# Another order of steps within a round, in four phases of a 12-sublayer kernel

**Profiler page.** How to read it: one execution, slowest core, us unless ns; L and a number is a source line. 1 busy time by engine, 2 the same in 40 slices (tenths; PEclk the granted TensorE clock), 3 DMA queues, 4 the chain that set the end, 5 groups by cost and what they waited for, 6 DMA issues and landing times. The chain is left out here.

```text
span 5592.5 us, 106980 instructions
## 1 busy us (share of the span) xinstructions
PE 4447.9 (80%) x37817; PEld 2766.0 (49%) x37817; DVE 3833.8 (69%) x10127; ACT 2404.4 (43%) x4553; POOL 1741.3 (31%) x2312
## 2 busy tenths in 40 slices
PE   5799999688860976778866488888566999788999
PEld 3122222366430874456644244444444777566777
DVE  7688888576867435877788477776686555585554
ACT  3488778511530124441122266666222444223444
POOL 3455444211447000111144344442343110362110
PEclk9799999889985567658877699999787999888999
DMA  1222221000341643110000223331000000000000
GB/s 55 50 55 51 44 52 38 1 2 6 134 156 38 157 104 74 39 33 2 1 0 0 38 56 56 56 60 34 21 0 1 1 0 0 1 1 5 9 8 10
DMA packets 211466, 202.43 MB, mean 36 GB/s; under 512 B 26195, under 2 KB 189263, under 8 KB 210431
## 3 DMA queue, kind: packets, MB, share of 16 engines
q1 hardware_dynamic: 211071, 197.26, 15.2%
HBM read 118.95 MB, written 72.88 MB: 34 GB/s over the span
## 5 line engine op out<-in xcount | busy, mean ns | idle before, releaser
L556 DVE TENSOR_REDUCE rotary_maxima<-rotary_ps_s 128x1 f32<-128x512 f32 x1024 | 644.4, 683 | 124.9 <-PE rotary_ps_s L722 122.6
L797 ACT ACTIVATE rotary_probs<-rotary_ps_s 128x512 f32<-128x512 f32 x1024 | 552.4, 597 | 134.4 <-PE rotary_ps_s L736 131.8
L2232 DVE SCALAR_TENSOR_TENSOR x<-moe_ps_out,moe_weights,x 128x128 f32 (+1 forms) x1024 | 286.0, 344 | 463.1 <-PE moe_ps_out L2273 435.2
L553 DVE CUSTOM_DVE_ANT_0 alibi_masked<-alibi_ps_s,alibi_added_mask 128x128 f32<-128x128 f32 (+3 forms) x1024 | 450.0, 487 | 212.9 <-PE alibi_ps_s L722 201.9
L2273 PEld LDWEIGHTS moe_ps_out<-w_last_moe_w,moe_hidden 128*128 128x128 f32 x4096 | 495.3, 192 | 109.0 <-issue 81.3
L2322 ACT ACTIVATE moe_hidden<-moe_ps_hidden,w_last_moe_b 128x512 f32<-128x512 f32 x512 | 345.4, 687 | 363.4 <-PE moe_ps_hidden L2260 351.7
L2273 PE MATMUL moe_ps_out<-w_last_moe_w,moe_hidden 128*128 128x128 f32 x4096 | 500.6, 275 | 0.0
L2260 PE MATMUL moe_ps_hidden<-moe_z,w_last_moe_w 128*128 128x512 f32 x1024 | 491.7, 603 | 0.0
L797 ACT ACTIVATE alibi_probs<-alibi_ps_s 128x512 f32<-128x512 f32 (+3 forms) x1024 | 394.3, 440 | 203.8 <-PE alibi_ps_s L744 198.5
L722 PE MATMUL rotary_ps_s<-rotary_k_stack,rotary_q_stack 64*128 64x512 bf16 x1024 | 252.3, 405 | 49.5 <-DMA rotary_k_stack<-rotary_parts 24.5
L221 POOL TENSOR_TENSOR moe_rstd<-moe_meanvar,eps 128x4 f32<-128x4 f32 x64 | 12.7, 199 | 872.8 <-DVE moe_meanvar L194 872.8
(11 more groups left out here) (496 smaller groups left out, 10440.8 us busy)
## 6 DMA issues: line engine op xcount, KB each, us to landing
rotary_parts<-rotary_part SPq DMA_DIRECT2D x96, 128.0 KB, 2.2
rotary_q_stack<-rotary_parts SPq DMA_DIRECT2D x192, 64.0 KB
rotary_k_stack<-rotary_parts SPq DMA_DIRECT2D x192, 64.0 KB
convolve_bands<-in_filters SPq DMA_DIRECT2D x192, 64.0 KB, 2.5
alibi_parts<-alibi_part SPq DMA_DIRECT2D x96, 128.0 KB, 2.3
alibi_q_stack<-alibi_parts SPq DMA_DIRECT2D x192, 64.0 KB
alibi_k_stack<-alibi_parts SPq DMA_DIRECT2D x192, 64.0 KB
delta_kq<-convolved SPq DMA_DIRECT2D x16, 512.0 KB, 3.6
```

The source lines that it names most:

```text
L553: v.tensor_tensor_reduce(masked[u % 4][:, 0:keys_of(blk)], scores, added_mask[:, T - keys_of(blk):], 1.0, -3e38, ALU.add, ALU.max, to).the ...
L556: v.tensor_reduce(to, scores, AXIS.X, ALU.max).then_inc(s.max_made, 1)
L797: nc.scalar.activation(probs[u % 8][:, 0:T - lo], ps_s2[(j - 2 + u) % 3][:, 0:T - lo], ACT.Exp).then_inc(s.exp_made, 1)
L2232: v.scalar_tensor_tensor(xb, ps_out[e % 2][:, b:b + 1, :], weights[par][:, b, e:e + 1], xb, ALU.mult, ALU.add).then_inc(s.added, 1)
```

**Timings so far.**

| what | before |
|---|---|
| median of 3 runs | 5602.02 us |
| the profiled execution: its own time, its span | 5594.32 us, 5592.5 us |
| TensorE busy, granted clock | 4447.9 us (80%), 0.856 |
| VectorE busy | 3833.8 us (69%) |
| ScalarE busy | 2404.4 us (43%) |
| GpSimd busy | 1741.3 us (31%) |
| delta output: first and last residual sum | 2221.8 to 2536.1 us |
| Fp4: first sum of the first phase, last sum of the second | 2831.1 to 4278.6 us |
| linear attention: first and last residual sum | 4867.0 to 5055.0 us |

**Reference program.**

```python
def fp4_linear(x, w):                 # blocks of 16: scale = max|x| / 6, values rounded to the Fp4 grid
    return einsum('bsk,nk->bsn', fp4_quant_dequant(x), fp4_quant_dequant(w))
h = silu(fp4_linear(n, w_gate)) * fp4_linear(n, w_up)      # 128 -> 352, n is the normalised x
x = x + 0.5 * fp4_linear(h, w_down)                        # 352 -> 128

# end of the delta attention: statistics of five sources, a gate, their mix
gate_in = concat([n, _stats(short), _stats(long_), _stats(wide), _stats(delta_out), _stats(v)], -1)
p = softmax((gelu(gate_in @ g1_w.T + g1_b) @ g2_w.T + g2_b) / exp(log_temp))
o = w_ctx[0]*short + w_ctx[1]*long_ + w_ctx[2]*wide + w_ctx[3]*delta_out + w_val*v   # weights from p
o = o * rsqrt(mean(o * o) + 1e-05) * onorm_w;  x = x + o @ o_w.T

# linear attention
q, k = elu(n @ qk_w + qk_b) + 1
z = 1 / (q . mean(k) + 1e-06);  kv = rope(k)^T n;  x = x + (rope(q) kv) * z + conv3(n)
```

**Change tried.** No instruction is added or removed within a sequence's work. The lists are put in another order, some lags grow by one, and in the delta output three steps are cut in two: the statistics (those of the convolved sources apart from the rest), the gates (the logits less their maximum apart from the rest) and the mixes (the sum of squares apart from the rest).

```diff
 # delta output, VectorE
-            def statistics(i, par):
+            def statistics_y(i, par):
                 ...
                 stat.did(v.tensor_reduce(to(0, 3, 0), y..., AXIS.X, ALU.add))
                 stat.did(v.tensor_reduce(to(0, 3, 2), y..., AXIS.X, ALU.max, apply_absolute_value=True))
+
+            def statistics(i, par):
                 dve.wait_ge(s.turned_read, 2 * i + 2)
                 ...
-            def gates(i, par):
+            def shifted_logits(i, par):
                 dve.wait_ge(s.logits_done, i + 1)
                 ...
                 gate.did(v.tensor_tensor(flat5(logits), flat5(logits), spread(top), ALU.subtract))
+
+            def gates(i, par):
                 dve.wait_ge(s.exp_made, i + 1)
                 ...
+            def mix_sums(i, par):
                 dve.wait_ge(s.mix_squared, i + 1)
                 mix.then(v.tensor_reduce(ssm[:], square_m..., AXIS.X, ALU.add))
-            pipelined(dve, k.seqs, [(2, statistics), (4, scale_mix), (3, gates), (3, mixes), (4, add)])
+            pipelined(dve, k.seqs, [(2, statistics_y), (4, scale_mix), (3, shifted_logits), (2, statistics), (3, gates), (3, mixes), (4, add),
+                                    (3, mix_sums)])
 # delta output, ScalarE
-            pipelined(act, k.seqs, [(2, squares), (2, hiddens), (3, exponentials), (4, output), (3, mix_squares), (2, gelus), (1, keep_turned)])
+            pipelined(act, k.seqs, [(2, squares), (3, exponentials), (2, hiddens), (4, output), (3, mix_squares), (2, gelus), (1, keep_turned)])
 # Fp4 feed-forward: VectorE, GpSimd, TensorE, ScalarE
             pipelined(dve, k.seqs, [
-                (0, on(dve, norm.dve_statistics)), (2, lambda i, par: hidden_values(i, par, (0, 1))),
-                (0, on(dve, quantise_n)), (2, lambda i, par: hidden_values(i, par, (2, 3))),
-                (2, quantise_hidden), (3, add)])
+                (3, lambda i, par: hidden_values(i, par, (0, 1))), (0, on(dve, norm.dve_statistics)),
+                (3, lambda i, par: hidden_values(i, par, (2, 3))), (1, on(dve, quantise_n)), (3, quantise_hidden), (4, add)])
-            pipelined(pool, k.seqs, [(0, on(pool, norm.pool)), (0, shifts), (3, finish_hidden), (0, finish_n)])
+            pipelined(pool, k.seqs, [(4, finish_hidden), (1, finish_n), (0, on(pool, norm.pool)), (0, shifts)])
-            pipelined(pe, k.seqs, [(2, gate_up), (3, down), (1, on(pe, norm.pe))])
+            pipelined(pe, k.seqs, [(3, gate_up), (4, down), (2, on(pe, norm.pe))])
-            pipelined(act, k.seqs, [(2, lambda i, par: gate(i, par, (0, 1))), (0, normalise), (2, lambda i, par: gate(i, par, (2, 3))),
-                                    (3, copy_hidden), (1, on(act, norm.act))])
+            pipelined(act, k.seqs, [(3, lambda i, par: gate(i, par, (0, 1))), (3, lambda i, par: gate(i, par, (2, 3))),
+                                    (4, copy_hidden), (2, on(act, norm.act)), (0, normalise)])
 # linear attention: VectorE, TensorE, ScalarE
-            unrolled(seqs, [(0, lambda i: norm.dve_statistics(dve, i, i % 4)), (3, mask), (3, inverse_sums), (2, features),
+            unrolled(seqs, [(0, lambda i: norm.dve_statistics(dve, i, i % 4)), (2, features), (3, mask), (3, inverse_sums),
                             (4, add), (0, lambda i: norm.dve_normalise(dve, i, i % 4))])
-            unrolled(seqs, [(3, sums), (2, features), (4, transpose_q), (4, local), (1, lambda i: norm.pe(pe, i, i % 4)), (4, output)])
+            unrolled(seqs, [(1, lambda i: norm.pe(pe, i, i % 4)), (3, sums), (4, transpose_q), (4, local), (4, output), (1, features)])
-            unrolled(seqs, [(3, keep_mean), (2, exponentials), (4, copy_q), (1, lambda i: norm.act(act, i, i % 4))])
+            unrolled(seqs, [(2, exponentials), (1, lambda i: norm.act(act, i, i % 4)), (3, keep_mean), (4, copy_q)])
```

More of the change, by code:

```diff
@@ L1747, in _, with to @@
             mix = Chain(dve, s.mix_steps, 10)
-            def statistics(i, par):
-                y, both = y_of(i), dv[par]
-                flat_y = y.rearrange("p b f (h e) -> p (b f h) e", e=DH)
-                flat_d = both[:].rearrange("p b f (h e) -> p (b f h) e", e=DH)
+            def to(lo, hi, n):
+                return stats[:, :, lo:hi, n, :]
+            def statistics_y(i, par):
+                y = y_of(i)
                 stat.start(i)
@@ L1757, in statistics @@
                 at_least(dve, s.rms_made, i)
-                def to(lo, hi, n):
-                    return stats[:, :, lo:hi, n, :]
                 stat.did(v.tensor_reduce(to(0, 3, 0), y.rearrange("p b f (h e) -> p b f h e", e=DH), AXIS.X, ALU.add))
                 stat.did(v.tensor_reduce(to(0, 3, 2), y.rearrange("p b f (h e) -> p b f h e", e=DH), AXIS.X, ALU.max, apply_absolute_value=True))
+            def statistics(i, par):
+                both = dv[par]
                 dve.wait_ge(s.turned_read, 2 * i + 2)
@@ L1772, in statistics @@
                 stat.then(v.tensor_scalar(means[:, :, 1, :], means[:, :, 1, :], 1.0 / DH, 1e-8, ALU.mult, ALU.max))
-            def gates(i, par):
+            flat = lambda t: t[:].rearrange("p b h f -> p b (h f)")
+            rows5 = lambda t: t[:].unsqueeze(1).broadcast_to([P, BLK, GH * 5])
+            spread = lambda t: t[:].rearrange("p b h -> p (b h)").unsqueeze(2).broadcast_to([P, BLK * GH, 5])
+            flat5 = lambda t: t[:].rearrange("p b h f -> p (b h) f")
+            def shifted_logits(i, par):
                 dve.wait_ge(s.logits_done, i + 1)
                 gate.start(i)
[L1778 to L1781, removed]
                 gate.then(v.tensor_tensor(flat(logits), ps_logits[:], rows5(inv_temp), ALU.mult))
```

**Effect.** Change in run time: -0.79%.

The changed kernel takes 5556.38 us, the median of four runs (5549.14 to 5560.66), against 5602.73 us for the kernel before beside it: a ratio of 0.9921 (95% interval 0.9901 to 0.9942). The forecast had the direction right and the size about double: -90 us forecast, -46 us measured.

A forecast was written before the change was run, and what follows sets the result against it. VectorE, running its steps in order and stopping at requests only just made, was taken to set the round in all three stages. Terms -92 + 15 - 19 = -96 us, softened to -90, gave 5512 us, range 5450 to 5585.

The forecast's parts named there:

- -92 for Fp4: Fp4 feed-forward, run twice: normalising one round ahead keeps 3.4 us a round, 109 us over 32 rounds, less about 17 us.
- +15 for the delta output: Delta output: 1.98 us exponentials wait goes, new logits wait of some 3.5 us comes; about +1 us a round, +15 us.
- -19 for the linear attention: Linear attention: the 4.07 us exponentials wait goes, but TensorE is nearly full; 1.2 us a round kept, -19 us.
- loop through GpSimd and the down product: Fp4: GpSimd's hidden-block finish, down product and next gate product loop over two rounds, returning some of 2.5 + 2.1 us.
- one more round of fill: Fp4: normalising one round ahead adds a round of fill in each phase, about 17 us, taken off the 109 us.
- The forecast's other side: Slower case, chance 0.08: Fp4 loop lasts as now, only fill and delta wait up to 3 us a round remain; about 5667 us.

**Why the forecast had the direction right and the size wrong.**

The kernel became 46 us faster (5602.73 to 5556.38 us) because the linear attention fell from 237.5 to 189.7 us and the two Fp4 feed-forwards by 13.0 and 11.6 us, while the delta output grew from 376.1 to 410.9 us. The forecast was -90 us: -92 for Fp4, +15 for the delta output, -19 for the linear attention. Measured were -24.6, +34.8 and -47.8 us, so the three terms missed by +67, +20 and -29 us, and it is luck that the last miss hides part of the other two in the sum.

**Fp4: the wait moved, it did not go (the step that failed).** The forecast took off two things a round, the 2.5 us wait of VectorE for the normalised block and about 2.1 us of a scaling step that stood still beside GpSimd, gave some back to a loop through GpSimd and the down product, and kept 3.4 us a round, 109 us in all. Between the first and the last residual sum the phases fell only from 294.0 and 292.5 us to 274.5 us each, 1.2 to 1.3 us a round. The wait for the normalised block went, 25.9 us in nine rounds, but in its place VectorE waited for the gate activation of the third and fourth hidden block, 30.2 us in ten rounds. Both are about 3 us. The old order had the normalised block's quantisation between the two pairs of hidden blocks, and this was the work that covered TensorE's and ScalarE's time for the second pair; the new order left about 1.3 us of statistics there. TensorE's clock made the new wait longer: behind a pause of 4.4 to 5.3 us a round TensorE made the products for the second pair at its lower level for most or all of the time (granted clock 0.50 in four of seven rounds read, as from 4053.4 to 4058.4 us, and 0.62 to 0.64 in the other three), where the kernel before made them at 1.00. With VectorE's residual sum moved into the gap between the two pairs, a round whose products ran at 1.00 had 0.59 us of this wait left, and the next one, at 0.62, had 1.73 us; how much of the 3 us is the clock and how much the missing cover was not separated. So only the scaling step's gain stayed (2.75 to 0.69 us), less 0.7 us that another step now loses beside GpSimd (0.21 to 0.93 us). The loop that the forecast feared was not the limit: with only that sum moved the two phases fell by another 25.9 us. The cost of one more round of fill was sized fairly: the first residual sum came 6.5 us later after the first statistics in each phase, 13 us in all against 17.

The scaling step's 2.75 us in the trace before reads as a standstill and not as slow work: it began at 4014.13, while GpSimd ran the operation below, and ended at 4016.88, 0.54 us after it.

```profile
4013.75 2.59 POOL L1981 TENSOR_TENSOR fp_hidden<-fp_hidden,fp_h_scale 128x1408 f32<-128x1408 f32 x1
```

The Trainium skill, in "SBUF — State Buffer", section "SBUF: two separate sides", says that the port pair of VectorE and GpSimd is "an exclusive lock, not a bandwidth split", held for a whole instruction. By that rule a VectorE step with two SBUF inputs that comes while a GpSimd operation reads SBUF waits for that operation to end and then runs in its own time; these rows agree to within 0.15 us, with 0.54 us left after the end against 0.69 us for the step undisturbed.

**Delta output: right sign, half the size.** The forecast saw that the logits are asked for before they can be ready, and priced the new wait at 3.5 us a round against 1.98 us that goes, about +1 us a round. The round went from 21.95 to 23.79 us, +1.84: between the mixes and the logits VectorE waited 2.2 us for the output product and 2.0 to 2.4 us for the logits themselves. About half of the loss comes from that place in the order: the wait for the exponentials (33.9 us in the stage before, 0.3 after) was traded for a wait for the logits, 43.5 us, and most of the statistics, which used to run while the logits were made, now stand behind that wait. With the logits put behind the statistics again the stage fell to 392.4 us, from 403.6 to 410.9 us in three traces with that place as changed. What the forecast left out is a second place, of about the same size: the scaling of the mix was taken out from the time between the end of the statistics and the exponentials that ScalarE then makes. With the logits behind the statistics and the sum of squares ahead of the residual sum, so that only this was left of the change, the stage took 387.7 us, against 376.1 and 371.8 us in two traces with the old delta output, and VectorE waited 43.5 us for the exponentials, against 33.9 and 32.9; TensorE's granted clock was lower there too (0.53 against 0.64 and 0.66), and its share was not separated. The place of the residual sum ahead of the sum of squares has no shown cost: taking the sum of squares first left the stage at 405.0 us, within the 403.6 to 410.9 us of those three traces, and once the logits were back in their old place it took off 4.7 us, less than this spread.

**Linear attention: right sign, two and a half times the size.** The forecast saw a 4.07 us wait for the exponentials but kept only 1.2 us a round, since TensorE looked nearly full; the stage gained 47.8 us, 3.0 us a round. The one row was high, since the wait was 2.8 us in the mean of the sixteen rounds, but the larger error was the limit. That was read from its busy share, 84%, without its clock: the granted clock in that stretch was 0.88, a mix of the two levels 1.2 and 2.4 GHz, and a share that is busy at the lower level is not a share of the limit: TensorE was busy 0.168 us for a matmul before and 0.143 after. With the requests a round ahead TensorE ran 6.6 instead of 5.0 matmuls a us at a granted clock of 1.00, and the sine products of VectorE's rotation fell from 0.96 to 0.41 us in the median; before, they ran at the same time as GpSimd's rotation of the queries (4942.5 to 4947.8 us), and now that runs apart from them. With TensorE asked for the features in the round of their use, and all else as changed, the stage took 286.0 us: VectorE's busy time stayed as short, and the wait for the features brought 7.2 us a round and a granted clock of 0.80. So the request a round ahead is what the gain hangs on. On VectorE's own account 23.4 of the 47.8 us are shorter work (177.1 to 153.7 us busy in the stage) and the rest less idle time, but the run with the late request had the same short work and lost, so this is no division of causes. The old lists with only that request moved were not tried; how the gain divides between the wait, the clock and the shorter rotations stays open.

**The forecast's other side.** That Fp4 would gain nothing and only the fill and the delta output's wait remain did not come; the delta output's part of it did in sign (+34.8 us, where it had up to 48 us). With the delta output put back as it was and the rest left changed, that stage took 371.8 us, the other stages kept their gain, and the kernel stood at 0.9887 of the time before (interval 0.9857 to 0.9917).

**What to carry to other kernels.**

A step that is moved takes its cover with it: before moving work out of a place, look which request of the same engine it was covering there, and price the wait that opens as well as the one that closes. Put own work where a request has been sent and not yet answered, and check with a row when the answer can be ready: asking for the logits before they can exist cost more than the wait that it removed. The largest wait in the list need not be the cause: in the delta output the 33.3 us wait of the residual sum could be taken away, the engine then waited that much longer for the logits, and the stage stayed as it was.

**What the runs showed of the hardware that was not expected.**

TensorE's granted clock changed with the order of the steps: with the same matmuls in the linear attention it was 0.88 in the old order (160 us in mid-stage), 1.00 with the features asked for a round ahead, and 0.80 with the features asked for late; over the whole stage it was 0.84, 0.92 and 0.78. In the Fp4 rounds of the changed kernel the gate and up products that began after 5.25 us of idle time ran at a granted clock of 0.50, two of them in 1.38 us, and later ones of the same shape in that round at 1.00, two in 0.76 us. Before, the pause lay ahead of the down product, and that product had the lower clock, where VectorE did not wait for it: the reordering moved the slow stretch to products that VectorE waits for.
